# Moving half of a group's shared-expert products into the expert loop, and reordering the last statistics and residuals

## The diff under test

TensorE does the first group's first two quarters of the shared product (16 records) inside the last but one expert, between the transposes of the last expert's rows and the second product; with two experts in use they come after the loop. Behind the loop, the fourth group's quarters stand one before the first sum, two before the second, one before the third, instead of two before the second and two before the third. VectorE takes the last group's statistics before the first two residuals. The wait for `w2m` moves ahead of the loop.

```diff
@@ -1148,9 +1148,7 @@
                 v.tensor_tensor(y[:, q, :], y[:, q, :], y[:, NT + q.start:NT + q.stop, :], ALU.add).then_inc(s_y3, 1)
 
             add_choices(0), add_choices(1), end_stats(0), add_choices(2), end_stats(1), add_choices(3)
-            end_stats(2), residual(0), end_stats(3), residual(1)
-
-            residual(2)
+            end_stats(2), end_stats(3), residual(0), residual(1), residual(2)
             dv.wait_ge(s_r[3], 2 * B - 1)
             for t in group_tiles(B - 1)[:2]:
                 last = v.tensor_scalar(total[:, t, :], sum_of(t), mv[3][:, t, 0:1],
@@ -1418,21 +1416,29 @@
             transpose_gathered(0, 0)
             ups(HALF_UPS - LATE_UPS, HALF_UPS)
 
+            pe.wait_ge(s_w2m, 1)
+
+            def down_part(c, k):
+                pe.wait_ge(s_gu, SU * c + k + 1)
+                for t in range(4 * c, 4 * c + 4):
+                    down(t, k)
+
             def expert(j, k):
                 expert_up(j, k)
                 with pe.If(j + LISTS_AHEAD < n):
                     prefixes(j + LISTS_AHEAD, k + LISTS_AHEAD)
                 with pe.If(j + 1 < n):
                     transpose_gathered(j + 1, (k + 1) % AHEAD)
+                    with pe.If(n < j + 3):
+                        with pe.If(n > 2) if k == 0 else nullcontext():
+                            pe.wait_ge(s_tok, j + 2 + START)
+                            down_part(0, 0), down_part(0, 1)
                 expert_down(j, k)
 
             repeated(pe, n, expert)
             pe.wait_ge(s_eg, 2 * n + START)
-            pe.wait_ge(s_w2m, 1)
-            def down_part(c, k):
-                pe.wait_ge(s_gu, SU * c + k + 1)
-                for t in range(4 * c, 4 * c + 4):
-                    down(t, k)
+            with pe.If(n < 3):
+                down_part(0, 0), down_part(0, 1)
 
             def downs(c):
                 for k in range(SU):
@@ -1444,11 +1450,13 @@
                     last = t_.matmul(sum_of(t), ident, y[:, t, :], start=False, stop=t in (3, 7, 11, 13, 15))
                 last.then_inc(s_sum, 1)
 
-            downs(0), downs(1), downs(2)
+            down_part(0, 2), down_part(0, 3)
+            downs(1), downs(2)
+            down_part(3, 0)
             sums(0)
-            down_part(3, 0), down_part(3, 1)
+            down_part(3, 1), down_part(3, 2)
             sums(1)
-            down_part(3, 2), down_part(3, 3)
+            down_part(3, 3)
             sums(2), sums(3)
 
 
```

## The program it belongs to

```python
x = x + layernorm(dilated_attention(layernorm(x)))     # x: 4 x 512 x 128, f32
flat = layernorm(x).reshape(2048, 128)
logits = flat @ gate_w                                  # 16 experts, top 2 by softmax + bias
# each expert takes at most 320 tokens; y is scaled by the token's logit
y_e = (silu(flat[idx_e] @ w1_e) * (flat[idx_e] @ w3_e)) @ w2_e * weight_e
out = scatter_add(y_e at idx_e) + mean over 2 of swiglu(flat; sw1, sw3, sw2)
x = x + layernorm(out)
```

## Baseline

| | us |
|---|---|
| time, median of 3 runs (130.16 to 130.21) | 130.18 |
| the profiled execution's own time | 130.31 |
| its span in the trace | 128.5 |
| TensorE busy in the span | 112.9 |
| VectorE busy | 97.8 |
| ScalarE busy | 61.7 |
| GpSimd busy | 59.4 |

### Profiler output for the unedited kernel

How to read it: one execution, slowest core, us unless ns; L and a number is a source line. 1 busy time by engine, 2 the same in 40 slices (tenths; PEclk the granted TensorE clock), 3 DMA queues, 4 the chain that set the end, 5 groups by cost and what they waited for, 6 DMA issues and landing times. The chain is left out here.

```text
span 128.5 us, 2801 instructions
## 1 busy us (share of the span) xinstructions
PE 112.9 (88%) x851; PEld 86.9 (68%) x855; DVE 97.8 (76%) x476; ACT 61.7 (48%) x170; POOL 59.4 (46%) x82
## 2 busy tenths in 40 slices
PE   6998999999999998999898899999998699899300
PEld 2438785686987775787764647876785699799300
DVE  4797698896699999989899876789443696178872
ACT  2187368567279943334452424536453100864551
POOL 2273244565996500000000777778777780007670
PEclk9999999999999999999999999999999999999985
DMA  4990000000089370000002685265111100990044
GB/s 116 354 332 9 0 0 0 5 0 3 0 286 360 151 218 3 5 0 0 8 0 48 193 234 159 52 148 73 52 61 48 48 8 15 304 316 26 0 163 163
DMA packets 9895, 12.73 MB, mean 99 GB/s; under 512 B 1549, under 2 KB 7311, under 8 KB 9875
## 3 DMA queue, kind: packets, MB, share of 16 engines
q1 hardware_dynamic: 6962, 7.02, 17.3%
q0 software_dynamic: 1504, 3.71, 10.4%
q10 hardware_dynamic: 1408, 1.77, 3.8%
HBM read 7.60 MB, written 5.05 MB: 98 GB/s over the span
## 5 line engine op out<-in xcount | busy, mean ns | idle before, releaser
L472 POOL TENSOR_TENSOR rstd<-var,half 128x4 f32<-128x4 f32 x16 | 17.8, 1113 | 28.2 <-DVE var L755 19.6
L526 POOL DMA_INDIRECT xg<-htab,tok x13 | 13.6, 1043 | 29.0 <-DVE tok L1070 25.2
L656 ACT ACTIVATE gu<-bank 128x256 f32<-128x256 f32 x32 | 13.8, 442 | 18.8 <-PE bank L1254 18.8
L1249 PE MATMUL bank<-hT,w1s 128*128 128x256 f32 x64 | 20.2, 397 | 0.0
L1254 PE MATMUL bank<-hT,w3s 128*128 128x256 f32 x64 | 19.7, 390 | 0.0
L1176 PE MATMUL bank<-idle 128*128 128x512 bf16 x62 | 16.7, 412 | 1.4 <-DVE idle L761 1.3
L1290 PE MATMUL bank<-w2m,gu 128*128 128x128 f32 x128 | 15.1, 276 | 1.4 <-issue 1.4
L551 POOL DMA_INDIRECT ytab<-ye,dst x13 | 14.2, 1095 | 4.0 <-issue 3.0
L1290 PEld LDWEIGHTS bank<-w2m,gu 128*128 128x128 f32 x128 | 14.6, 192 | 1.8 <-issue 1.8
L657 ACT ACTIVATE upc<-bank 128x256 f32<-128x256 f32 x32 | 13.7, 444 | 0.0
L1176 PEld LDWEIGHTS bank<-idle 128*128 128x128 bf16 x66 | 6.7, 104 | 8.5 <-issue 3.6
(11 more groups left out here) (178 smaller groups left out, 216.6 us busy)
## 6 DMA issues: line engine op xcount, KB each, us to landing
ytab<-zeros POOLq DMA_DIRECT2D x8, 256.0 KB, 3.8
htab<-h SPq DMA_DIRECT2D x4, 264.0 KB, 2.8
y<-ytab SPq DMA_DIRECT2D x4, 256.0 KB, 5.3
y<-ytab ACTq DMA_DIRECT2D x4, 256.0 KB, 6.0
out<-x_in SPq DMA_DIRECT2D x3, 256.0 KB, 2.2
cst<-in_constants SPq DMA_DIRECT2D x1, 661.5 KB, 5.8
w1e<-in_L_ffn_ew SPq DMA_DIRECT2D x5, 128.0 KB, 2.4
w3e<-in_L_ffn_ew SPq DMA_DIRECT2D x5, 128.0 KB, 2.6
```

The costliest lines, as they stand in the source:

```text
L472: g_.tensor_tensor(rstd[k][:, q], var[k][:, q], half[:], ALU.pow).then_inc(s_r[k], 1)
L526: g_.indirect_dma_start(out=xg[:, place, :], out_offset=None, in_=htab[:, :], in_offset=bass.IndirectOffsetOnAxis(ap=rows_at, axis=0), bou ...
L656: s_.activation(gu[:, at, half_], bank[UP_BANK[u]][:, 0:256], ACT.Silu)
L1249: t_.matmul(bank[UP_BANK[u]][:, 0:256], w1s[:, k // HB, 128 * (k % HB):128 * (k % HB) + 128], hT[:, at:at + 256], start=True, stop=True)
```

## Timing with the edit

The kernel now needs 2.6% more time.

The changed kernel takes 133.65 us (133.07 to 134.31, 4 runs) against 130.19 us: a ratio of 1.0262, 95% interval 1.0209 to 1.0315. It is slower. The profiled execution took 134.31 us with a span of 132.5 us, 4.0 us more than the span before. Executions of one kernel on the chips of the experiments scatter by over 1%; the ratios given leave disturbed ones out.

What follows compares the result with a forecast made beforehand. GpSimd's scatters during the experts release the final loads; then VectorE, fed by TensorE's sums, sets the end. 130.18 - 0.48 + 0.1 gives about 129.8 us, taken as 129.85; range 129.4 to 130.4.

Steps and rivals of the forecast that it cites:

- the sum: Whole kernel: 130.18 us less 0.48 gained in the final stage plus 0.1 lost at the loads, about 129.8 us.
- The strongest way to a slower end: Earlier experts: skipping added code costs TensorE a few tenths each, last scatter slips 1 us more, about 130.8 us; slower 0.18.
- TensorE 1.5 us behind: Fourth expert's second product: 16 records ahead of it take 1.95 us, so TensorE falls behind by about 1.5 us.
- The scatters, 0 to 0.5 us late at the loads: Last expert: first scatter starts 0.45 us late, about 0.4 comes back; cost at final loads 0 to 0.5, likeliest 0.1.
- The final stage, 0.48 us gained: Third sum ends about 0.9 us earlier, so third statistics follow the fourth addition at once: 0.48 us gained through the last store.
- A side remark: Final stage: 1.8 us of shared products gone from ahead of the first sum, which waits for loads and starts no earlier.
- the forecast chain: Final stage: earlier third sum and statistics carry through GpSimd's power and ScalarE's normalisation to third residual and last store, 0.48 us.

Runs made afterwards that it cites:

- The second kernel: Changed kernel with 80 instead of 16 never-run records in the fifth unrolled body's block: 129.99 us beside 130.45 us, ratio 0.9963.

## Review

### Why the prediction was wrong

The prediction said 129.85 us, faster; the change took 133.65 us, 2.6% slower. The main cause is a stall of TensorE's instruction supply at the exit of the expert loop, 3.96 us instead of 0.66 us, followed by a fall of its clock to 1.2 GHz that cost another 2.8 us by estimate; part of this was won back by the moved work, and the end came 4.0 us late. The stall is one record: the branch out of the loop took 3.44 us, and 0.33 us in the kernel before. That it is never-run code was shown both ways: the kernel before with the same block put only into the last three unrolled loop bodies, which five experts never reach, took 133.37 us (ratio 1.0254) with a gap of 3.73 us, and the changed kernel without the block in those three bodies took 129.89 us beside 129.74, with a gap of 0.83 us.

- **What failed: the sum had no term for the exit.** It took TensorE to be 1.5 us behind after the added records and then to go on as before, with the shared products done in time and the first sum waiting for its loads as ever. In fact the products ahead of the first sum ended at 117.88 us, against 111.91 us before, and the first sum waited for them. The kernel before had idle times of 0.66 and 0.74 us at and just behind the exit, put down to "issue"; the prediction used neither, and took the exit as free of change.
- **The mechanism.** The transfers that fit TensorE's code are 16 KB each. Eight unrolled bodies grew by about 2.25 KB each (an estimate, from 32 records of weight loads and matmuls and a few branches, at the 256 instructions to 16 KB of the Trainium skill, "Runtime: NRT & Kernel Launch", section "Instruction fetch mechanics"). The leap from the fifth expert over three unused bodies then landed in code not yet loaded: of the seven traced kernels three stalled, and in these a 16 KB transfer ran during the branch, and the branch ended 1.4 to 1.5 us after it; in the four that did not, the branch was over before the transfer at the exit began. The Trainium skill says in the same section that a taken branch to a place outside the loaded blocks has to wait until the target's block is fetched; the traces agree: this branch took 3.4 to 3.8 us in the three kernels (gaps of 3.7 to 4.2 us) against 0.3 to 0.4 us in the four (gaps of 0.7 to 1.0 us). Adding some 8 KB more of never-run code to the fifth body, so that a block came some 4 us before the exit, removed the stall (129.99 us, ratio 0.9963, interval 0.9933 to 0.9992).
- **The strongest way to a slower end was put in the wrong place.** It had the skipped code cost a few tenths in each earlier expert and end at 130.8 us. The earlier experts lost nothing: from the second expert's second product to the third's it took 4.55 us after and 4.56 us before (85.08 to 89.63, and 84.83 to 89.39). The skipping branches were there, at 0.21 to 0.36 us each in the first three experts, but they were covered by other work: TensorE was 0.25 us late at the loop's start and 0.25 us late at the second expert's second product.
- **TensorE 1.5 us behind: right.** The last expert's second product began 1.70 us later, of which 0.25 us was there at the loop's start already, ahead of any added record.
- **The scatters, 0 to 0.5 us late at the loads: the mechanism right, the size off.** The last expert's first scatter started 1.17 us late, not 0.45, and took 0.98 instead of 1.38 us, as foreseen, since VectorE's products had moved behind it. The last scatter began 0.50 us late (104.99 against 104.49), yet the loads of `y` went out 0.28 us earlier, as it landed after 2.5 instead of 3.3 us.
- **The final stage, 0.48 us gained: right, but out of sight in the changed kernel**, where TensorE was late for all of it. A side remark there was wrong: 1.8 us of products were said to be gone from ahead of the first sum, but of the 16 records moved away 8 were replaced by the fourth group's first quarter, so about 0.9 us went. In the kernel with the three unused blocks removed, the stretch from the first addition to the third residual fell from 12.26 to 11.79 us. With the stall away by the extra dead code the ratio of 0.9963 makes 0.48 us of 130.2; the forecast sum was 0.38. How much of that is the forecast chain's is not shown, as two idle times behind the loop, 0.66 and 0.74 us before, changed too (1.02 us and none), so that the two are so near may be luck. With the blocks removed instead, the ratio 1.0022 (0.9976 to 1.0068) leaves the gain undecided.

What stays open is where exactly the edges of the blocks lie: the estimate of the code's size is not that fine. With the conditional fallback taken out the stall was about as long (133.35 us, gap 4.23 us), so that branch is not its cause.

### What to carry to other kernels

Code added to an unrolled loop that is left early can be paid for by every body between the last one run and the code behind, run or not: leave it out of the bodies that need not hold it, and look at the branch out of the loop, and at the row just behind the exit for idle time put down to "issue" or to a releaser that had long been done. A stall there costs more than its own length when TensorE's clock falls after it, so a change that only rearranges work is to be read first at the loop's exit and at the granted clock, then at its own lines.

### What the runs showed of the hardware that was not expected

Never-run code moved the time both ways: about 6.6 KB in three bodies cost 2.5%, and 8 KB in another body removed the loss of 2.6%. The branch that leaves the loop took 0.33 to 0.44 us in four kernels and 3.38 to 3.81 us in three, while the branch back to the loop's top took 0.22 to 0.25 us in all seven. The granted clock fell after TensorE had been idle for 3.96, 4.23 and 3.73 us behind the loop (the last two with the fallback taken out, and with never-run code in the kernel before), and after waits of 2.13 and 2.48 us ahead of the first sum in two executions with never-run code in the fifth body (16 records then took 3.19 and 3.32 us instead of 1.95); it did not after the 0.74 us wait of the kernel before. In these two executions, of 132.69 and 133.0 us, the first addition of `y` began at 112.66 and 113.93 us instead of 111.90. So a late `y` costs more than its lateness when the clock falls in the wait. The second kernel's ten other executions took 129.55 to 130.43 us; why `y` came late is open.
